# Large attention in a single-core kernel: products for maxima, products for weights and the weighing alternate block by block on TensorE; three PSUM banks for maxima, one for the weighed values

**Trace summary.** One profiled execution on the slowest core, in us unless ns is written; L12 is line 12 of the kernel. 1 busy time (PEld: TensorE's weight loads), 2 busy tenths in 40 slices (PEclk: granted clock), 3 DMA queues, 4 the chain that ended last, 5 costly groups with the idle time before them and its releaser, 6 DMA issues.

```text
span 3257.5 us, 51668 instructions
## 1 busy us (share of the span) xinstructions
PE 2714.2 (83%) x19391; PEld 1598.4 (49%) x19394; DVE 2085.3 (64%) x4390; ACT 1539.0 (47%) x2916; POOL 1011.9 (31%) x1084
## 2 busy tenths in 40 slices
PE   3999895588888888759999999794799965478999
PEld 1555454244344444335666666553576742234556
DVE  8887316788888888755666666546555559534221
ACT  1545212388888888715666666320233336221110
POOL 4220011477777777702232332201221213000000
PEclk9999898799999999959999999797899987888999
DMA  4432000144444444330000000100322310020000
GB/s 112 76 73 40 30 1 18 26 99 103 101 101 97 103 102 101 82 128 1 1 1 1 1 1 1 38 1 21 63 57 52 62 52 1 1 76 0 7 7 13
DMA packets 376137, 150.38 MB, mean 46 GB/s; under 512 B 282160, under 2 KB 370352, under 8 KB 374896
## 3 DMA queue, kind: packets, MB, share of 16 engines
q1 hardware_dynamic: 375888, 147.09, 20.1%
HBM read 58.16 MB, written 15.47 MB: 23 GB/s over the span
## 4 chain that ended last, share of the span: by engine, by line
PE 59%; DVE 25%; DMA 7%; issue 3%; POOL 3%; SPq 2%; ACT 1%; POOLq 0%; DVEq 0%; ACTq 0%
DVE l_mx L1474 11%; PE psum L969 10%; PE psum L1737 7%; PE psum L985 6%; PE psum L1362 5%; PE psum L298 3%; PE psum L1729 3%; PE psum L1774 3%; PE psum L1371 3%; PE psum L1383 3%; PE psum L279 2%; PE psum L1746 2%; DMA l_max_dram<-l_nmaxt 2%; DVE l_nmax L348 2%; PE psum L1763 2%
## 5 line engine op out<-in xcount | busy, mean ns | idle before, releaser
L1474 DVE TENSOR_REDUCE l_mx<-psum 128x1 f32<-128x512 f32 x1024 | 652.3, 683 | 100.5 <-PE psum L1362 100.0
L1526 ACT ACTIVATE l_probs_i<-psum,l_mx,l_sq 128x1024 uint8<-128x1024 f32 x512 | 616.0, 1203 | 75.1 <-PE psum L1371 61.9
L1627 POOL CAST l_probs_t<-l_probs_x 128x2048 bf16<-128x2048 uint8 x256 | 483.6, 1890 | 79.6 <-DMA l_probs_x<-l_probs_i 66.7
L422 ACT ACTIVATE l_probs<-psum 128x512 f32<-128x512 f32 (+1 forms) x512 | 250.7, 541 | 380.1 <-PE psum L282 215.6
L348 DVE TENSOR_REDUCE l_nmax<-psum 128x2 f32<-128x512 f32 (+1 forms) x512 | 293.5, 612 | 126.4 <-PE psum L265 98.9
L969 PE MATMUL psum<-l_yT,l_up 128*128 128x512 f32 (+2 forms) x640 | 289.1, 599 | 1.7 <-issue 0.9
L1876 ACT ACTIVATE l_swapped<-psum,l_cols 64x512 f32<-64x512 f32 x256 | 174.6, 682 | 227.5 <-PE psum L1737 224.3
L1362 PE MATMUL psum<-l_stack0k,l_stack0q 96*128 96x512 bf16 x512 | 179.9, 392 | 65.5 <-DVE l_mx L1474 34.5
L1817 DVE SCALAR_TENSOR_TENSOR l_by_cos<-psum,l_cols,l_rope 128x512 f32<-128x512 f32 x128 | 96.1, 751 | 196.7 <-ACT l_swapped L1876 191.1
L1362 PE MATMUL psum<-l_stack1k,l_stack1q 96*128 96x512 bf16 x512 | 175.5, 383 | 52.5 <-DVE l_mx L1474 34.8
L1931 POOL TENSOR_TENSOR l_q<-l_by_cos,l_swapped 128x512 f32<-128x512 f32 x64 | 81.4, 1271 | 385.6 <-DVE l_swapped L1819 385.6
(11 more groups left out here) (349 smaller groups left out, 4954.1 us busy)
## 6 DMA issues: line engine op xcount, KB each, us to landing
l_q_stack<-l_parts_dram SPq DMA_DIRECT2D x192, 64.0 KB
l_k_stack<-l_parts_dram SPq DMA_DIRECT2D x192, 64.0 KB
l_probs_x<-l_probs_i SPq DMA_TRANSPOSE x256, 2.7
l_parts_dram<-l_parts0q SPq DMA_DIRECT2D x16, 192.0 KB, 2.0
l_parts_dram<-l_parts0k SPq DMA_DIRECT2D x16, 192.0 KB, 4.6
l_parts_dram<-l_parts1q SPq DMA_DIRECT2D x16, 192.0 KB, 2.0
l_parts_dram<-l_parts1k SPq DMA_DIRECT2D x16, 192.0 KB, 4.6
x_res<-x SPq DMA_DIRECT2D x4, 512.0 KB, 5.7
```

Source lines behind the costliest of these rows:

```text
L422: e.activation(self.probs[m % 6][:, a, :], self.kit.bank(3 + u % 3)[:, 0:2 * w], ACT.Exp).then_inc(s.weights, 1)
L1474: e.tensor_reduce(self.mx[:, n % 4, b:b + 1], self.kit.bank(u % 2), AX.X, ALU.max).then_inc(s.maximum, 1)
L1526: e.activation(self.probs_i[n % RING][:, half * HALF:(half + 1) * HALF], self.kit.psum[:, (2 + 2 * (u % 2)) * BANK:(4 + 2 * (u % 2)) * BAN ...
L1627: e.tensor_copy(self.probs_t[n % RING].rearrange("p (c two) n -> p c two n", two=2), pairs).then_inc(s.whole, 1)
```

**Starting point.**

| | before |
|---|---|
| median of 3 runs | 3261.41 us (3251.06 to 3263.7) |
| profiled execution: own time / span | 3259.3 us / 3257.5 us |
| busy: PE, DVE, ACT, POOL | 2714.2, 2085.3, 1539.0, 1011.9 us |
| first product for maxima to last weighing product | 624.9 to 1377.1 us |
| mean granted TensorE clock, 700 to 1300 us | 1.00 |

**Reference program.**

```python
B, N, C = x.shape                                   # B * N = 2048 tokens, C = 256
q = (x @ Wq + bq).reshape(1, B * N, H, hd)          # H = 16, hd = 16
kv = (cond @ Wkv + bkv).reshape(1, -1, 2, H, hd)
...
q = _fq_sym(q, axis=-1); k = _fq_sym(k, axis=-1); v = _fq_sym(v, axis=2)
attn = jnp.einsum('bhqd,bhkd->bhqk', q, k)
attn = jax.nn.softmax(attn.astype(jnp.float32), axis=-1)
attn = _fq_unsigned(attn, axis=-1)                  # 8 bits, scaled by the row's largest weight
out = jnp.einsum('bhqk,bhkd->bhqd', attn, v)
return out @ Wp + bp
```

**Change tried.** On TensorE each of a step's four blocks is now one product for maxima, one score product of the step two back, and a quarter (four products) of the weighing of the step six back. The weighing of a head's first tile is not spread: it stands whole at the end of its step. The maxima have banks 0 to 2, so a product waits for the maximum three blocks back; the scores have banks 3 to 6; the weighed values of every head use bank 7, so the first weighing of a head waits until the head before was copied out. VectorE makes that copy after the first maximum of a step, where it made it after the fourth. ScalarE's exponential no longer waits by itself for the DMA that read its buffer four steps back; its wait for the bias, which GpSimd issues behind the widening of those weights, stays. The class `Turned` gets a flag that no caller in the diff sets.

```diff
+MAX_RING = 3
...
     def attend_tensor(self, e):
         n_steps = len(self.STEPS)
         for n in range(n_steps + LATE):
             for b in range(NBLK):
                 if n < n_steps:
                     self.max_products(e, n, b)
-                if b % 2 == 1 and 2 <= n <= n_steps + 1:
-                    self.score_products(e, n - 2, b // 2)
-            if n >= LATE:
-                self.weigh(e, n - LATE)
+                if 2 <= n <= n_steps + 1:
+                    self.score_products(e, n - 2, b)
+                if n >= LATE and self.STEPS[n - LATE][1] > 0:
+                    self.weigh(e, n - LATE, b)
+            if n >= LATE and self.STEPS[n - LATE][1] == 0:
+                for quarter in range(4):
+                    self.weigh(e, n - LATE, quarter)
...
-        if u >= 2:
-            e.wait_ge(s.maximum, u - 1)
-        e.matmul(self.kit.bank(u % 2), self.stacks[h % 2][0][0:KR, t * P:(t + 1) * P],
+        if u >= MAX_RING:
+            e.wait_ge(s.maximum, u - MAX_RING + 1)
+        e.matmul(self.kit.bank(u % MAX_RING), self.stacks[h % 2][0][0:KR, t * P:(t + 1) * P],
...
-    def score_products(self, e, n, half):
+    def score_products(self, e, n, b):
         s, (h, t) = self.s, self.STEPS[n]
-        u = 2 * n + half
-        if u >= 2:
+        u = 2 * n + b // 2
+        if u >= 2 and b % 2 == 0:
             e.wait_ge(s.weights, u - 1)
-        for b in range(2):
-            m = e.matmul(self.kit.bank(2 + 2 * (u % 2) + b), ...)
-        m.then_inc(s.score_mm, 1)
+        m = e.matmul(self.kit.bank(3 + 2 * (u % 2) + b % 2), ...)
+        if b % 2 == 1:
+            m.then_inc(s.score_mm, 1)
 
-    def weigh(self, e, n):
+    def weigh(self, e, n, quarter):
         s, (h, t) = self.s, self.STEPS[n]
-        if t == 0 and h >= 2:
-            e.wait_ge(s.raw, h - 1)
-        e.wait_ge(s.whole, n + 1)
-        for j in range(NT):
-            m = e.matmul(self.kit.bank(6 + h % 2)[:, t * HD:(t + 1) * HD], self.probs_t[n % RING][:, j, :],
+        if quarter == 0:
+            if t == 0 and h >= 1:
+                e.wait_ge(s.raw, h)
+            e.wait_ge(s.whole, n + 1)
+        for j in range(4 * quarter, 4 * quarter + 4):
+            m = e.matmul(self.kit.bank(7)[:, t * HD:(t + 1) * HD], self.probs_t[n % RING][:, j, :],
                          self.v_nat[:, j, h * HD:(h + 1) * HD], start=j == 0, stop=j == NT - 1)
-        m.then_inc(s.weighed, 1)
+        if quarter == 3:
+            m.then_inc(s.weighed, 1)
...
     # attend_vector
-            if n > LATE and self.STEPS[n - LATE - 1][1] == NT - 1:
-                self.copy_raw(e, self.STEPS[n - LATE - 1][0])
+                if b == 0 and n > LATE and self.STEPS[n - LATE - 1][1] == NT - 1:
+                    self.copy_raw(e, self.STEPS[n - LATE - 1][0])
...
     # exponentials, on ScalarE
         if half == 0:
             e.wait_ge(s.bias, n + 1)
-            if n >= RING:
-                e.wait_ge(self.crossed(n), DMA * (n // RING))
         e.wait_ge(s.score_mm, u + 1)
         e.activation(self.probs_i[n % RING][:, half * HALF:(half + 1) * HALF],
-                     self.kit.psum[:, (2 + 2 * (u % 2)) * BANK:(4 + 2 * (u % 2)) * BANK], ACT.Exp,
+                     self.kit.bank(3 + 2 * (u % 2), 2), ACT.Exp,
```

More of the change, by code:

```diff
@@ L731, with __init__ @@
 class Turned:
-    def __init__(self, kit, src, dst, turns, copies_a, copies_v, affine=None):
-        self.kit, self.src, self.dst, self.affine = kit, src, dst, affine
+    def __init__(self, kit, src, dst, turns, copies_a, copies_v, affine=None, pairs=False):
+        self.kit, self.src, self.dst, self.affine, self.pairs = kit, src, dst, affine, pairs
         self.turns, self.copies_a, self.copies_v = turns, copies_a, copies_v
@@ L746, in tensor @@
                     arrives(e, t)
-                m = e.transpose(self.kit.bank(n)[:, i * P:(i + 1) * P], self.src[:, t, c * P:(c + 1) * P], self.kit.ident)
+                out = self.kit.bank(n)[:, i * P:(i + 1) * P]
+                if self.pairs:
+                    pair = self.kit.bank(n)[:, i // 2 * 2 * P:(i // 2 + 1) * 2 * P]
+                    out = pair.rearrange("p (s i n) -> p i s n", s=2, i=2)[:, i % 2]
+                m = e.transpose(out, self.src[:, t, c * P:(c + 1) * P], self.kit.ident)
             m.then_inc(self.turns, 1)
@@ L1359, in max_products @@
             e.wait_ge((s.stack0, s.stack1)[h % 2], 6 * DMA * (h // 2 + 1))
-        if u >= 2:
-            e.wait_ge(s.maximum, u - 1)
-        e.matmul(self.kit.bank(u % 2), self.stacks[h % 2][0][0:KR, t * P:(t + 1) * P],
+        if u >= MAX_RING:
+            e.wait_ge(s.maximum, u - MAX_RING + 1)
+        e.matmul(self.kit.bank(u % MAX_RING), self.stacks[h % 2][0][0:KR, t * P:(t + 1) * P],
                  self.stacks[h % 2][1][0:KR, b * BANK:(b + 1) * BANK], start=True, stop=True).then_inc(s.max_mm, 1)
-    def score_products(self, e, n, half):
+    def score_products(self, e, n, b):
         s, (h, t) = self.s, self.STEPS[n]
-        u = 2 * n + half
-        if u >= 2:
+        u = 2 * n + b // 2
+        if u >= 2 and b % 2 == 0:
             e.wait_ge(s.weights, u - 1)
-        for b in range(2):
-            m = e.matmul(self.kit.bank(2 + 2 * (u % 2) + b), self.stacks[h % 2][0][0:KR, t * P:(t + 1) * P],
-                         self.stacks[h % 2][1][0:KR, half * HALF + b * BANK:half * HALF + (b + 1) * BANK],
-                         start=True, stop=True)
-        m.then_inc(s.score_mm, 1)
-    def weigh(self, e, n):
-        s, (h, t) = self.s, self.STEPS[n]
-        if t == 0 and h >= 2:
-            e.wait_ge(s.raw, h - 1)
-        e.wait_ge(s.whole, n + 1)
-        for j in range(NT):
-            m = e.matmul(self.kit.bank(6 + h % 2)[:, t * HD:(t + 1) * HD], self.probs_t[n % RING][:, j, :],
+        m = e.matmul(self.kit.bank(3 + 2 * (u % 2) + b % 2), self.stacks[h % 2][0][0:KR, t * P:(t + 1) * P],
+                     self.stacks[h % 2][1][0:KR, b * BANK:(b + 1) * BANK], start=True, stop=True)
+        if b % 2 == 1:
+            m.then_inc(s.score_mm, 1)
+    def weigh(self, e, n, quarter):
+        s, (h, t) = self.s, self.STEPS[n]
+        if quarter == 0:
[4 more added lines that the diff above has]
+            m = e.matmul(self.kit.bank(7)[:, t * HD:(t + 1) * HD], self.probs_t[n % RING][:, j, :],
                          self.v_nat[:, j, h * HD:(h + 1) * HD], start=j == 0, stop=j == NT - 1)
-        m.then_inc(s.weighed, 1)
+        if quarter == 3:
+            m.then_inc(s.weighed, 1)
     def vector(self, e):
@@ L1473, in maximum @@
             e.wait_ge(s.weights, 2 * (n - 3))
-        e.tensor_reduce(self.mx[:, n % 4, b:b + 1], self.kit.bank(u % 2), AX.X, ALU.max).then_inc(s.maximum, 1)
+        e.tensor_reduce(self.mx[:, n % 4, b:b + 1], self.kit.bank(u % MAX_RING), AX.X, ALU.max).then_inc(s.maximum, 1)
     def largest(self, e, n):
@@ L1484, in copy_raw @@
         e.tensor_copy(self.raw[:, :, h * HD:(h + 1) * HD],
-                      self.kit.bank(6 + h % 2)[:, 0:D].rearrange("p (t d) -> p t d", t=NT)).then_inc(s.raw, 1)
+                      self.kit.bank(7)[:, 0:D].rearrange("p (t d) -> p t d", t=NT)).then_inc(s.raw, 1)
     def scalar(self, e):
```

**Outcome.** Run time went up by 7.3%.

| | before | after |
|---|---|---|
| median | 3256.23 us (3249.88 to 3263.7, 4 runs) | 3491.32 us (3490.83 to 3499.9, 4 runs) |
| ratio, 95% interval | | 1.0727, 1.0694 to 1.076 |
| profiled execution: own time / span | 3259.3 / 3257.5 us | 3491.15 / 3489.4 us |
| attention steps, first product for maxima to last weighing | 624.9 to 1377.1 us | 623.6 to 1611.4 us |
| mean granted TensorE clock, whole span | 0.932 | 0.801 |

The kernel became 7.3% slower. The attention steps account for it: 988 us in place of 752, 236 us more, beside 232 us in the spans.

What follows compares the result with a forecast made beforehand. The prediction took a loop of DVE and TensorE, closed by program order and two banks, to bound the kernel. It summed 3261 - 49 (faster steps) + 8 (late casts) = 3220 us, range 3206 to 3252.

Steps and rivals of the forecast that it cites:

- what bounded the kernel before: Attention steps: DVE and TensorE in a loop closed by program order and two banks, 2.89 us a step, no engine full.
- the step to come: Attention steps: ACT becomes the limit at 2.70 us, DVE needing 2.55; 0.19 us saved a step, 49 us over 256.
- the price of a late cast: Once a head, POOL's cast, 2.58 us late behind the stacks' load, costs 0.5 us; 8 us for 16 heads.
- the quarter's earlier place: TensorE's order: the first weighing quarter stands about 1.8 us earlier in its step, so the slack nearly vanishes.
- The strongest counter-case: Early weighing waits for casts in most steps, coupling TensorE to GpSimd and the DMA; 3265 us, no separate chance given.
- The rest of the program: Everything outside the attention steps: claimed untouched by the change, with no term in the sum.
- VectorE's earlier copy of a finished head: Copy of a finished head on DVE: costs nothing while DVE has 0.15 us spare a step.

**Why the prediction was wrong.**

**The main cause.** The measured outcome, 3491.32 us for 3256.23, is TensorE's clock. Early in the attention, at 649.7 us, a cast of GpSimd came 4.64 us late behind the loads of the next head's operands; TensorE stopped for 2.81 us, and its granted clock went from 1.00 to 0.50 (2.4 to 1.2 GHz) at 651.0 us and stayed there for the 960 us that the attention still had. At half the clock a step is 3.84 us of TensorE's own work, in place of 2.89 us before the change. With the six loads spread over six tiles, and nothing else altered, the longest such stop in the body of the attention was 0.9 us, the clock stayed at 1.00 and the changed kernel took 3148.5 us, 3.2% less than before the change. Spreading the loads in the kernel before moved nothing (ratio 1.0, interval 0.9987 to 1.0013).

**Right: what bounded the kernel before.** The prediction said that VectorE and TensorE wait for each other in a loop closed by the program order and the two banks, and that the third bank and the alternation open it. With the clock kept, VectorE is busy 499.6 of 500 us.

**Off in size: the step to come.** The prediction took 2.70 us, from two exponentials that start at 1102.28 and 1103.63 in the old timeline, 1.35 us apart, and read that distance as back to back. By the rows it held a wait for score products, the two of this row of TensorE:

```profile
1102.92 0.59 PE L1371 MATMUL psum<-l_stack0k,l_stack0q 96*128 96x512 bf16 x2
```

They end at 1103.51; in the changed kernel with its clock, exponentials that wait for nothing start 1.19 us apart (900.44 behind 899.25), which from 1102.28 is 1103.47. So ScalarE isn't the limit, and VectorE sets the step at 2.48 us (807 maxima in the 500 us from 700 to 1200). The gain by the mechanism was 0.41 us a step (2.89 less 2.48), 105 us over 256 steps, where 49 us were forecast; with spread loads 102 us were measured. VectorE's own 2.55 us was a little too long as well.

**The step that failed: the price of a late cast.** The prediction saw that one late cast per head would stop TensorE, and priced it at 0.5 us for each of 16 heads, 8 us. It had taken the lateness of the old kernel in the middle of the stage, 2.58 us, and left it unchanged while making the steps faster. At the first load it was 3.07 us before the change and 4.64 us after it. Counted from that load, the transposed weights came 1.1 us later than before (why isn't shown beyond 0.5 us more that the six loads spent in SyncE's queue), and TensorE reached the weighing 3.5 us earlier, so 1.8 us of slack became a stop of 2.81 us. With the 16 products in one run again TensorE reached the weighing 1.5 us later than with the quarters, which is the price of the quarter's earlier place (the prediction said 1.8); the rest of the 3.5 us stands in the faster steps, which the prediction left out here. And it counted the stop as its own length. Behind the stop TensorE had half the clock, and the bill was 1.36 us (3.84 less 2.48) for each of some 250 steps, 340 us. The strongest counter-case, that the weighing waits for casts in most steps and brings 3265 us, had the right place but not the right number of stops, which was one, and again only the price of waiting.

**Why the clock did not come back.** The prediction used the clock of 1.00 as a fixed condition; it was a state that one interruption ended. With one pause put into the kernel before, which stopped TensorE for 2.94 us by the trace, that kernel too stayed at 0.50 for the rest of the attention, with TensorE busy 460.00 of 460 us, and took 3371.6 us. With a pause in the changed kernel with spread loads, the clock was 1.00 up to it and 0.50 behind it, 3324.8 us. When eight later steps of that kernel had fifteen of their sixteen weighing products left out, the clock was back within 7.0 us (from the last full set at 1092.55 to the first fast product at 1099.58) and stayed for the rest: 3212.9 us. So neither order of work came back by itself, and with the weighing thinned for a while the clock did. How little has to be left out, and for how long, isn't shown.

The Trainium skill, page "TensorE: Matmul & The Clock Gate", section "HAM oscillation — how this bites in real kernels", warns that waits between groups of matmuls make the clock fall again. That part agrees with the trace: 1.00 before the stop of 2.81 us, 0.50 after it. The page's Part 1, "What's actually happening", says of the clock that "the default state is throttled, and activity releases the throttle". Here the measurement differs and decides: TensorE was busy in 952.0 of the 953 us from 651 to 1604 us and was granted 0.50 throughout.

**Two side points.** The rest of the program didn't move, as forecast: 620 us ahead of the stage had 493.2 us of TensorE's work before and 493.5 us after. VectorE's earlier copy of a finished head was to cost nothing because VectorE had 0.15 us to spare in a step. That reason fails: with the clock kept it was busy 499.6 of 500 us. No run moves the copy alone, so its cost isn't shown; the loading of weights for the weighing waited 2.8 us for it in the whole stage.

**What stays open.** What makes a stop bring the clock down isn't settled, and its length alone doesn't decide. In the attention 2.81, 2.94 and 7.32 us did it, and 0.9 us didn't. With the weighing in one run again, the changed kernel took 3162.9 us in one of four runs and 3479 to 3486 us in three, and in the traced one of the three the fall came 0.5 us after a stop of only 1.15 us. So the weighing in quarters isn't the only way into the fall. And at 550 us, in work that the change doesn't touch, both kernels have the same stop of 2.15 us:

```profile
553.28 0.33 PE L1338 MATMUL psum<-ident_b,l_k_parts 128*128 128x128 bf16 x3 [2.15 <-DVE l_amq L1447]
```

```profile
551.98 0.48 PE L1344 MATMUL psum<-ident_b,l_k_parts 128*128 128x128 bf16 x3 [2.15 <-DVE l_amq L1459]
```

In the trace of the kernel before (first row) the clock is 1.00 before and after it; in that of the changed kernel it is 0.50 from 552.0 to 555.4, and the same three products take 0.48 in place of 0.33 us. So a single run with a pause says less than four; that the changed kernel fell in four of four runs, and with spread loads in none of four, is what carries the main cause.

**What to carry to other kernels.**

A faster step uses up the slack of everything whose latency doesn't shrink with it: before shortening a loop, take the longest periodic delay in it (here six loads in the queue of the transposes) and count it against the new step, not the old. Where TensorE's order puts an instruction that depends on such a transfer between independent products, price the stop not by its length alone but also by what half the clock would cost until something brings it back; here 2.81 us became 343 us, the distance from 3148 to 3491 us. When a stage gets slower and every engine seems to wait for TensorE, read the granted clock by stretch first, find the microsecond at which it falls, and look at what stood still just before.

**What the runs showed of the hardware that was not expected.**

- A TensorE that was busy all the time stayed at 1.2 GHz: 952.0 of 953 us in the changed kernel, 460.00 of 460 us in the old order after one pause. The same stage had come up by itself, at about 637 us in the changed kernel, while only long products stood in it (the first weighing product is at 643.1).
- The state has a memory longer than the thing that causes it: one stop of 2.81 us decided the next 960 us, and eight steps with little weighing (1092.7 to 1114.4 us, the clock back at 1099.6) decided the rest of the stage, at 1.00 up to 1268 us.
- The fall doesn't keep to the stop: it came 2.1 us into the stop of 2.81 us, but 0.5 us behind the stop of 1.15 us and 1.1 us behind that of 2.94 us, while TensorE was at work.
- At half the clock both orders had the same step, 3.84 us, where at full clock it was 2.89 and 2.48 us; the clock row of the page shows that it isn't the work that changed.
